# A graph network on one core: the attention's accumulators loaded a stage ahead, 64-column third products in the message layers, and late runs summed from twelve row buffers

### What does this kernel compute?

```python
# layer 0: attention, for each of 8 relations; then, per target node, a softmax over its edges
e = leaky_relu(s[src] + d[dst], negative_slope=0.2)
m = segment_max(e, dst);  w = exp(e - m[dst]);  alpha = w / segment_sum(w, dst)[dst]
out = out + segment_sum(alpha[:, None] * h[src], dst) + bias[r]
# layer 2: three message layers
for i in range(3):
    agg = segment_sum(x[src] @ W_msg[i], dst)
    x = x @ W_self[i] + agg + b[i]          # relu between the layers
# layer 3: an MLP on every edge, its rows averaged at the source node
h = relu(relu(concatenate([x[dst], edge_attr]) @ W1.T + b1) @ W2.T + b2)
agg = segment_sum(h, src) / maximum(count, 1)
```

### Which lines change?

There are three parts. In `node_tables`, ScalarE's queue issues the load of `acc` when the score tables and the group row are in; SyncE's queue issued it in `attention` before. VectorE waits for it only ahead of its first use of `acc`, in the third turn. The order of work in `node_tables` is changed too: the group row is loaded first, the one-hots are built ahead of the other rows' arrival, and 13 of the 25 products with `w_self` and their adds come behind the products by visit. In the message layers the part of zeros is dropped: part 2 is a product with 64 columns, which goes to partitions 0 to 63 and 64 to 127 of the bank in turns, behind all the products of parts 0 and 1. In `tile_sums` there are 12 row buffers and 6 banks for 6 and 4, and 148 quads for 150, in laps of 24 and a rest of 4. The new file also holds a first, longer definition of `tile_sums` with pieces of `edge_loop` in it; the second definition replaces it before anything is called, and it is left out here.

```diff
@@ -44,9 +44,11 @@
 EB = 6
 TABLE_LAP = 9
 EARLY = (NB3 // EB - TABLE_LAP - 2) * 2 * EB
-LAP = 15
-LATE = -(-(Q2 - EARLY) // LAP) * LAP
+LAP = 24
+LATE = -(-(Q2 - EARLY) // 4) * 4
 LOADS = 6
+LATE_LOADS = 12
+BANKS = 6
 BIG = float(2.0 ** 100)
 SLOPE = 0.2
 EPS = 1e-5
@@ -66,6 +68,7 @@
 LEAD = 3
 
 assert NB3 % EB == 0 and EB % RECS == 0
+assert LAP % LATE_LOADS == 0 and LAP % BANKS == 0 and LAP % 4 == 0 and LATE_LOADS % 2 == 0
 assert (2 * EB) % LOADS == 0 and (2 * EB) % 4 == 0 and EARLY <= P and LATE <= 2 * P
 assert EARLY * UNIT <= (TABLE_LAP * EB + 1) * B * P - NT * (P - 1) - NT * (UNIT - 1)
@@ -464,63 +467,68 @@
         bias_sum = sb("bias_sum", [P, D])
         tab_loaded, fresh_ready, self_ready = sem("tab_loaded"), sem("fresh_ready"), sem("self_ready")
         hot_step, by_visit_ready, by_visit_copied = sem("hot_step"), sem("by_visit_ready"), sem("by_visit_copied")
-        v_loaded, none_ready = sem("v_loaded"), sem("none_ready")
+        v_loaded, none_ready, groups_loaded = sem("v_loaded"), sem("none_ready"), sem("groups_loaded")
         block = c.enter_context(nc.Block())
 
         @block.sync
         def _(sp):
+            sp.dma_start(group_b[:], k.visit_f[0, 1:1 + NV].partition_broadcast(P)).then_inc(groups_loaded, 16)
             for w in range(2):
                 sp.dma_start(tab[:, w], k.score_row[w].rearrange("(a g n) -> g a n", a=2, n=P)).then_inc(tab_loaded, 16)
-            sp.wait_ge(none_ready, 1)
-            sp.dma_start(group_b[:], k.visit_f[0, 1:1 + NV].partition_broadcast(P)).then_inc(v_loaded, 16)
             sp.dma_start(prev_b[:], k.visit_f[0, 0:NV].partition_broadcast(P)).then_inc(v_loaded, 16)
             sp.dma_start(k.att_row[:], k.visit_i[0:2, :].rearrange("(a i) c -> a i c", a=1)).then_inc(v_loaded, 16)
             sp.dma_start(k.start_row[:], k.start_i.rearrange("(a p) c -> a p c", a=1)).then_inc(v_loaded, 16)
+            sp.wait_ge(none_ready, 1)
             sp.dma_start(k.slots[:, SLOTS - 1, :], none[:]).then_inc(v_loaded, 16)
+
+        @block.scalar
+        def _(act):
+            act.wait_ge(groups_loaded, 16)
+            act.wait_ge(tab_loaded, 32)
+            act.dma_start(k.acc[:], k.table[0:(NG + 1) * P, :].rearrange("(g k) f -> k g f", k=P)).then_inc(k.acc_loaded, 16)
 
         @block.tensor
         def _(pe):
+            def selves(some):
+
+                for t in some:
+                    m = pe.matmul(self_ps[:, t // 8, (t % 8) * D:(t % 8 + 1) * D], k.x_t[:, t * P:(t + 1) * P], k.w_self[:],
+                                  start=True, stop=True)
+                return m
+
             pe.matmul(self_ps[:, 3, CW - D:CW], k.ones_f[0:R + 1, :], k.biases[:], start=True, stop=True)
-            for t in range(NT):
-                m = pe.matmul(self_ps[:, t // 8, (t % 8) * D:(t % 8 + 1) * D], k.x_t[:, t * P:(t + 1) * P], k.w_self[:],
-                              start=True, stop=True)
-            m.then_inc(self_ready, 1)
+            selves(range(FIRST_TILES))
             pe.wait_ge(tab_loaded, 32)
-            pe.wait_ge(hot_step, 8)
+            pe.wait_ge(hot_step, 4)
             for w in range(2):
                 for i in range(2):
                     for a in range(2):
                         m = pe.matmul(v_ps[:, 2 * w + i, :], tab[:, w, a, :], visit_hot[:, a, i * CW:(i + 1) * CW],
                                       start=(a == 0), stop=(a == 1))
             m.then_inc(by_visit_ready, 1)
+            selves(range(FIRST_TILES, NT)).then_inc(self_ready, 1)
 
         @block.vector
         def _(dve):
             v = nc.vector
             step = Steps(dve, hot_step)
             v.memset(none[:], 0.0).then_inc(none_ready, 1)
-            dve.wait_ge(v_loaded, 16 * 5)
+            step(v.tensor_scalar(hundred[:, 0:1], k.iota_p[:], 0.0, None, ALU.add))
+            step(v.tensor_scalar(hundred[:, 1:2], k.iota_p[:], 100.0, None, ALU.add))
+            dve.wait_ge(groups_loaded, 16)
+            for a in range(2):
+                step(v.tensor_scalar(visit_hot[:, a, :], group_b[0:100, :], hundred[0:100, a:a + 1], None, ALU.is_equal))
+            dve.wait_ge(v_loaded, 16 * 4)
             step(v.tensor_copy(over_row[:], k.start_row[:, :, 2]))
             step(v.tensor_scalar(over_row[:], over_row[:], float(SLOTS - 1), None, ALU.is_lt))
             step(v.tensor_reduce(over_any[:], over_row[:], AX, ALU.max))
             step(v.tensor_copy(k.heavy_i[:], over_any[:]))
-            step(v.tensor_scalar(hundred[:, 0:1], k.iota_p[:], 0.0, None, ALU.add))
-            step(v.tensor_scalar(hundred[:, 1:2], k.iota_p[:], 100.0, None, ALU.add))
-            for a in range(2):
-                step(v.tensor_scalar(visit_hot[:, a, :], group_b[0:100, :], hundred[0:100, a:a + 1], None, ALU.is_equal))
 
             fresh = k.fresh[:, :, 0]
             v.memset(k.fresh[:, :, 1:2], 0.0).then_inc(fresh_ready, 1)
             step(v.tensor_tensor(fresh, group_b[:], prev_b[:], ALU.not_equal))
             step(v.tensor_scalar(fresh, fresh, -BIG, None, ALU.mult))
             step(v.tensor_copy(k.group_v[:], group_b[:]))
-            dve.wait_ge(self_ready, 1)
-            step(v.tensor_copy(bias_sum[:], self_ps[:, 3, CW - D:CW]))
-            for q in range(4):
-                t0, t1 = 8 * q, min(8 * q + 8, NT)
-                step(v.tensor_tensor(k.pre[:, t0:t1, :], k.x_n[:, t0:t1, :],
-                                     self_ps[:, q, 0:(t1 - t0) * D].rearrange("p (t d) -> p t d", d=D), ALU.add))
-            step(v.tensor_tensor(k.pre[:], k.pre[:], bias_sum[:].unsqueeze(1).to_broadcast([P, NT, D]), ALU.add))
             dve.wait_ge(by_visit_ready, 1)
             v.tensor_copy(k.dst_v[:], v_ps[:, 2:4, :].rearrange("p i c -> p (i c)")).then_inc(by_visit_copied, 1)
             dve.wait_ge(by_visit_copied, 1)
@@ -529,6 +537,13 @@
             step(v.tensor_tensor(dst_rest[:], k.dst_v[:], k.dst_parts[:, 0], ALU.subtract))
             step(v.tensor_copy(k.dst_parts[:, 1], dst_rest[:]))
             step(v.tensor_tensor(k.dst_parts[:, 2], dst_rest[:], k.dst_parts[:, 1], ALU.subtract))
+            dve.wait_ge(self_ready, 1)
+            step(v.tensor_copy(bias_sum[:], self_ps[:, 3, CW - D:CW]))
+            for q in range(4):
+                t0, t1 = 8 * q, min(8 * q + 8, NT)
+                step(v.tensor_tensor(k.pre[:, t0:t1, :], k.x_n[:, t0:t1, :],
+                                     self_ps[:, q, 0:(t1 - t0) * D].rearrange("p (t d) -> p t d", d=D), ALU.add))
+            step(v.tensor_tensor(k.pre[:], k.pre[:], bias_sum[:].unsqueeze(1).to_broadcast([P, NT, D]), ALU.add))
             dve.wait_ge(by_visit_copied, 2)
 
 def group_records(nc, k):
@@ -762,7 +777,7 @@
                                                   [sem("count_written0"), sem("count_written1")])
         deg_added, dst_copied = sem("deg_added"), sem("dst_copied")
         iota_ready, run_start, passed = sem("iota_ready"), sem("run_start"), sem("passed")
-        acc_loaded, rec_written = sem("acc_loaded"), sem("records_written")
+        rec_written = sem("records_written")
         iota_high = sb("iota_high", [P, NT])
         block = c.enter_context(nc.Block())
         A_LOOP = LONG // RING
@@ -802,7 +817,6 @@
             for o in range(4):
                 load(Turn(o), 0)
 
-            sp.dma_start(k.acc[:], k.table[0:(NG + 1) * P, :].rearrange("(g k) f -> k g f", k=P)).then_inc(acc_loaded, 16)
             turns(sp, 0, step)
             records(PARTS, EP + P - PARTS * CR)
             sp.wait_ge(rec_written, 16 * (PARTS + 1))
@@ -1095,6 +1109,8 @@
 
                     dve.wait_ge(count_ready, n(B, B))
                     v.tensor_tensor(k.out_deg[:], k.out_deg[:], near[:, s, AW:SW], ALU.add).then_inc(deg_added, 1)
+                if past and n.it is None and n.o == 2:
+                    dve.wait_ge(k.acc_loaded, 16)
                 if past:
                     groups = nc.values_load_multi_w_load_instructions(
                         k.att_row[0:1, 1, bass.ds(n(B, -2 * B), B)], engines=[mybir.EngineType.DVE],
@@ -1120,7 +1136,6 @@
             v.memset(k.out_deg[:], 0.0).then_inc(run_start, 1)
             dve.wait_ge(run_start, 5)
             dve.wait_ge(iota_ready, 1)
-            dve.wait_ge(acc_loaded, 16)
             turns(dve, -2, step)
             dve.wait_ge(acc_step, NB0 * B)
             dve.wait_ge(deg_added, NB0)
@@ -1661,7 +1676,7 @@
             return c.semaphore(f"msg_{n}")
 
         L, S = 3, 5
-        parts = sb("parts", [P, 2, NT, 4, D], BF16)
+        parts = sb("parts", [P, 2, NT, 3, D], BF16)
         rest = sb("rest", [P, S, D])
         extra = sb("extra", [P, AW], F16)
         extra_t = sb("extra_t", [D, NP])
@@ -1750,13 +1765,15 @@
             def sums(l, i, some, first, last):
                 q = orders[l][i]
                 out = total[:, (l * DC + i) % 3, 0:cols[q]].rearrange("p (g d) -> p g d", d=GN)
+                near = lambda t: k.chunk[:, q % HELD, 0:groups_of_chunk(q), t * GN:(t + 1) * GN]
```

(187 more changed lines are left out.)

283 lines of the change are left out of this document (added).

### What does the profiler show before the change?

One profiled execution on the slowest core, in us unless ns is written; L12 is line 12 of the kernel. 1 busy time (PEld: TensorE's weight loads), 2 busy tenths in 40 slices (PEclk: granted clock), 3 DMA queues, 4 the chain that ended last, 5 costly groups with the idle time before them and its releaser, 6 DMA issues. The chain is left out here.

```text
span 3496.8 us, 73559 instructions
## 1 busy us (share of the span) xinstructions
PE 2758.7 (79%) x15668; PEld 1909.6 (55%) x15669; DVE 2298.1 (66%) x7334; ACT 1363.1 (39%) x2945; POOL 1922.0 (55%) x1867
## 2 busy tenths in 40 slices
PE   7357877777777777774979978988889889995677
PEld 4235665655665666662433435555555666763675
DVE  7379999999999999995242245444445555662554
ACT  1045555555555555552000014444444444441001
POOL 0257777777777777740020006777777777774000
PEclk7556555556666666666979979898898999997887
DMA  4354444444444444333553413333333444542562
GB/s 137 81 138 115 125 143 114 125 116 141 125 125 124 134 126 109 107 112 80 169 175 99 119 23 75 85 82 82 82 82 79 119 137 134 138 131 90 186 193 88
DMA packets 585099, 405.99 MB, mean 116 GB/s; under 512 B 438593, under 2 KB 505460, under 8 KB 583990
## 3 DMA queue, kind: packets, MB, share of 16 engines
q1 hardware_dynamic: 446184, 124.84, 16.3%
q10 hardware_dynamic: 79200, 176.66, 14.0%
q0 software_dynamic: 59344, 100.63, 11.1%
HBM read 216.53 MB, written 210.09 MB: 122 GB/s over the span
## 5 line engine op out<-in xcount | busy, mean ns | idle before, releaser
L828 POOL DMA_INDIRECT at_hs<-table,at_rec_s x976 | 1047.9, 1074 | 357.0 <-issue 231.2
L2278 POOL DMA_INDIRECT edge_rows<-el_rows,el_idx x816 | 841.0, 1031 | 262.9 <-issue 231.3
L866 ACT CAST at_count_s<-near_ps 128x400 f16<-128x400 f32 x976 | 482.8, 495 | 690.5 <-PE near_ps L969 673.7
L969 PE MATMUL near_ps<-at_pair_hot,at_src_low_hot 128*128 128x425 f16 x976 | 477.8, 490 | 272.8 <-ACT at_count_s L866 211.6
L941 PEld LDWEIGHTS sums_ps<-at_hw,at_hit 128*128 128x128 f32 x1952 | 470.0, 332 | 34.3 <-issue 29.5
L941 PE MATMUL sums_ps<-at_hw,at_hit 128*128 128x66 f32 x1952 | 441.0, 407 | 8.6 <-DVE acc L1015 8.6
L969 PEld LDWEIGHTS near_ps<-at_pair_hot,at_src_low_hot 128*128 128x128 f16 x976 | 138.6, 142 | 380.0 <-ACT at_count_s L866 284.9
L1007 DVE TENSOR_SCALAR at_pair_hot<-iota_wide,at_rec_s 128x400 f16<-128x400 f16 x976 | 321.9, 332 | 0.1
L1015 DVE SCALAR_TENSOR_TENSOR acc<-acc,at_fade,sums_ps 128x66 f32 x976 | 267.0, 274 | 16.0 <-PE sums_ps L941 8.9
L2351 PE MATMUL el_h_ps<-w,el_h 128*128 128x128 f32 x1632 | 258.0, 306 | 0.0
L2519 DVE TENSOR_TENSOR el_idx<-el_place,el_aside 128x8 uint32<-128x8 f32 x102 | 17.3, 170 | 364.9 <-DMA edge_rows<-el_rows,el_idx 363.8
(11 more groups left out here) (432 smaller groups left out, 4840.4 us busy)
## 6 DMA issues: line engine op xcount, KB each, us to landing
slots<-at_count_s ACTq DMA_DIRECT2D x122, 850.0 KB
el_rec<-attr SPq DMA_DIRECT2D x816, 32.0 KB
chunk<-slots SPq DMA_DIRECT2D x256, 100.0 KB
attr<-in_edge_attr SPq DMA_DIRECT2D x16, 1472.0 KB
ts_rows<-edge_rows SPq DMA_DIRECT2D x80, 288.0 KB
chunk<-slots ACTq DMA_DIRECT2D x208, 100.0 KB
el_quad_rows<-edge_rows ACTq DMA_DIRECT2D x72, 288.0 KB
ts_rows<-edge_rows ACTq DMA_DIRECT2D x70, 288.0 KB
```

The costliest lines, as they stand in the source:

```text
L828: pool.indirect_dma_start(hs[:, s, u, :], None, k.table, bass.IndirectOffsetOnAxis(rec[:, s, u, 0:1].bitcast(U32), 0)).then_inc(gathered[s ...
L866: a.copy(count[:, (n.o + d) % 2, i, 0:AW], near[:, (n.o + d) % 2, 0:AW]).then_inc(count_ready, 1)
L969: pe.matmul(near[:, s, 0:SW], low_hot[:, s, i, :], pair_hot[:, s, i, :], start=False, stop=True, skip_group_check=(i > 0)).then_inc(near_r ...
L2278: pool.indirect_dma_start(k.edge_rows, bass.IndirectOffsetOnAxis(idx[:, o % RECS, 4 * h + u:4 * h + u + 1], 0), rows[:, j, u, :], None).th ...
```

### How fast was the old version?

| | before |
|---|---|
| time, median of 3 runs | 3499.94 us (3487.4 to 3972.6) |
| profiled execution, time | 3498.48 us |
| profiled execution, span | 3496.8 us |
| TensorE / VectorE / ScalarE / GpSimd busy in the span | 79% / 66% / 39% / 55% |
| start of attention, 118 to 206 us: what the DMA engines moved | at most 38 GB/s to 157 us, 224 to 226 GB/s from 160 to 188 us |
| message layers, 1870 to 2050 us: TensorE busy; granted clock | 176.35 of 180 us; 1.00 |
| message layers, 1792 to 2050 us: products of parts 0 and 1 (L1755); of part 2 and zeros (L1757) | 525; 525 |
| late sums, 3215 to 3450 us: granted clock; DMA engines' busy share; moved | 0.78 to 0.83; 0.60 to 0.62; 182 to 191 GB/s |

### What did the forecast say?

Attention waits for the `acc` load, TensorE bounds the message layers, and VectorE waits for rows in the late sums. Stages follow each other, so 36 + 45 + 54 = 135 us take 3500 to 3365; predicted 3366 us, range 3330 to 3425.

### Did it help?

New time over old: 0.9549, so faster.

The changed kernel takes 3338.24 us (median of 4 runs, 3330.27 to 3346.96) beside 3495.01 us for the kernel before (4 runs of it here); the ratio is 0.9549, with a 95% interval of 0.9517 to 0.9581. The forecast was 3366 us. Of before, one run of 3972.6 us stands far from the others and is left out of the ratio.

What follows compares the result with a forecast made beforehand.

Steps and rivals of the forecast that it cites:

- the early load: Start of attention: issuing the load of `acc` some 43 us earlier, in `node_tables`, ends VectorE's wait; 36 us saved.
- the message layers: TensorE-bound stage: a pair of neighbouring products in the two array halves costs one slot; 45 us saved.
- the late sums: Stage of 150 quads at 1.55 us: twelve buffers can feed 1.2 us a quad, 148 take 178 us; 54 saved.
- its 56 us: Message products on TensorE: half of 525 x 0.215 = 113 us, saved if pairs in the two halves overlap.
- the allowance for weight loads: Message products on TensorE: weight loads between overlapping pairs lower the expected saving from 56 to 45 us.
- the step on depth: Summing of quads: DMA engines only 0.61 busy, so twelve buffers can feed 1.2 us a quad; 54 us saved.

### Why was the prediction right, and where it was wrong?

The measured 3338.24 us lie in the range of 3330 to 3425, 28 us below the forecast of 3366, and the change is faster as forecast. But the sum came out near for partly wrong reasons: it priced the early load, the message layers and the late sums at 36, 45 and 54 us, and in the stages they gained 34.6, 28.4 and 97.3 us.

**Main cause.** Most of the gain lies in the late sums, which went from 232.1 to 134.8 us, and most of that comes from the lap length. With laps of 12 for 15 as the only edit to the kernel before, the time fell from 3496.3 to 3435.6 us, and a quad took 1.08 us for 1.55. A lap of 15 is a multiple neither of six buffers nor of four banks and one-hots: at every seam, where one lap of the unrolled loop ends and the next begins, three buffers were used again after three quads, and the loads, issued in order, had to wait for them. With twelve buffers and laps of 15 the DMA engines still stood idle for 10 us at such a seam, until a load could be issued. A lap of 15 has a second cost that the same edit takes away: VectorE's read of the lap's tile numbers took 3.4 us at seven of its ten starts, and 0.86 us with laps of 12. How the two share the gain was not separated; that the lap brings it is shown. The stage's 97.3 us are then (1.55 - 1.08) x 150 = 70 us for the seams, (1.08 - 0.91) x 148 = 25 us for the depth of twelve buffers, and 2 us for two quads fewer.

**The step that failed** was the one on the late sums: that VectorE's 107.2 us of waiting for rows were a lack of depth, which twelve buffers would cure to 1.2 us a quad, saving 54 us.
- The cause was wrong. Twelve buffers with the laps of 15 kept took 3492.3 us for 3496.3, no measurable difference; with the laps changed and six buffers kept, the whole change still took 3353.7 us. Depth pays only once the seams are gone. The wait was also misread: 42.9 of the 107.2 us are one wait ahead of the first quad, and it stayed at 43.2 us after the change.
- The size was wrong as well. TensorE's price of 1.18 us a quad was its busy time at a granted clock of about 0.80. With laps of 24 and six buffers the granted clock is 1.00 and the busy time 145.2 / 148 = 0.98 us a quad; fed without gaps, with twelve buffers, a quad takes 0.91 us. The forecast held the clock of a starved engine fixed while it took away what starved it.

The trace of before had the sign of the seams, in what its DMA engines moved in 40 slices of 3215 to 3450 us:

```profile
GB/s 293 197 257 176 235 95 230 114 271 93 214 174 296 69 193 171 308 110 215 164 249 95 187 160 304 102 186 173 290 104 175 187 280 111 170 159 284 140 124 177
```

From the sixth slice on the rate falls to between 69 and 111 GB/s in every fourth one, up to the last lap; four slices are 23.5 us, the time of 15 quads. A mean share of 0.61 over such a pattern is no spare capacity that depth alone can use.

**The early load** was priced at 36 us. The mechanism held: VectorE's 53.94 us of waiting for the accumulators went, waits of 10.9 us for records and 8.0 us for gathers came in its place, and the first update of the accumulators is 30 to 35 us earlier in the five traces that have this part (34.6 in that of the whole change). In time this part alone gained 25.2 us (ratio 0.9914 to 0.9947, that is 19 to 30 us), so the term was somewhat too large. The rest is seen in the profiled execution only as a slower late-sums stage with unchanged code (235.6 us for 232.1) and a slightly longer end. Why that is so stays open.

**The message layers** were priced at 45 us: a pair of 64-column products in the two halves costs about one slot. That the halves overlap was right. A product then takes 0.117 us; with all of them in one half it takes 0.221, and the whole kernel 30.6 us more. The Trainium skill, page "TensorEngine Tiling (Array Packing)", section "Theoretical Speedup", gives up to twice the rate for a dimension of 64 or less; the traces agree, with 0.221 / 0.117 = 1.89. For 18 full chunks of 25 that is 18 x 25 x (0.215 - 0.117) = 44 us, just the price, though the way there was not: its 56 us took all 525 products for 512 columns wide, and 75 have 128, and the allowance for weight loads had no measured source. But the stage gained 28.4 us (27.0 with this part alone). What was missed is that TensorE's shorter chunks met ScalarE while that was still issuing loads: 48 in 37.8 us, while the DMA engines moved 343 GB/s in the mean. The first activation stands behind them in ScalarE's order, TensorE waited 9.74 us for it (before, the longest wait for an activation was 1.9 us), and then ran at a granted clock of 0.50 for some 5 us. With that one activation moved ahead of the last 16 of the 48, the stage fell from 230.1 to 217.0 us, 41.5 below before, and the time from 3338.2 to 3318.0 us.

Two errors partly offset each other: 17 us too much in the message stage, 43 us too little in the late sums. That the total fell in the range does not vindicate the step on depth, which was mistaken about the cause.

### What carries over to other kernels?

When a loop is unrolled by a number that its ring sizes don't divide, look at how soon each buffer is used again at the seam: the shortest distance and the order of issue set the depth there, and more buffers do not lengthen it. Look at the DMA rate in short slices for a period as long as the lap before reading its mean as spare room, and take the wait ahead of a stage's first item out of a sum of waits. Price an engine that will be fed better at the clock it is granted when busy, and when it gets faster, ask which activations stand behind load issues in another engine's order.

### What was unexpected of the hardware?

Issuing loads can hold a compute engine for tens of us. An issue of a chunk load on ScalarE's queue has a median of 360 ns and a maximum of 2047 ns in the trace of the changed kernel; 48 of them took 37.8 us while the DMA engines moved 343 GB/s in the mean, and no activation could pass. The Trainium skill, page "DMA: Bandwidth & Descriptors", section "Issuing engines are not separate DMA queues", calls the sequencer's time to initiate a DMA usually small beside the DMA itself; here the 48 issues cost the wait of 9.74 us, and moving the activation ahead of 16 of them shortened the stage by 13.1 us, so in this stretch the measurement decides against taking it as small.

Reading a few numbers from a tile into an engine's registers can take longer than its work on a quad. The read of a lap's 15 tile numbers on VectorE took 1.55 us three times and 3.4 us seven times in the kernel before; the read of 12 took 0.86 us each time. VectorE's own work on a quad is 0.69 + 0.28 us. Why three more numbers cost so much, no run here shows.

TensorE's granted clock in the late sums went with its stops: 0.78 to 0.83 before; 0.86 with twelve buffers and laps of 15; 1.00 with six buffers and laps of 24, where it idles 12.9 of 140 us in short stops, and with laps of 12. At one seam of the kernel with twelve buffers and laps of 15, TensorE executed in 3.5 of 8 us, and for the next 7 us its clock was 0.51, which is the lower of its levels, 1.2 GHz for 2.4, nearly throughout. So the seams cost not only their own idle time, but also part of the pace between them.
